# The experts' programs of a graph and mixture-of-experts layer, moved into the block of the node stage before them

**Profile.** How to read it: one execution, slowest core, us unless ns; L and a number is a source line. 1 busy time by engine, 2 the same in 40 slices (tenths; PEclk the granted TensorE clock), 3 DMA queues, 4 the chain that set the end, 5 groups by cost and what they waited for, 6 DMA issues and landing times. The chain is left out here.

```text
span 2828.2 us, 49180 instructions
## 1 busy us (share of the span) xinstructions
PE 2313.9 (82%) x10496; PEld 1678.8 (59%) x10497; DVE 1872.3 (66%) x4161; ACT 1160.5 (41%) x2656; POOL 1164.2 (41%) x1091
## 2 busy tenths in 40 slices
PE   4698688887877887527999999442999999999997
PEld 3455455555555655416777777331776666777765
DVE  6556488987988888698999998752333444333343
ACT  5344366766767766623444334220111111111111
POOL 1377577777777777303111110474111111111111
PEclk9899799998999999858999999555999999999999
DMA  7779888999988988405999997783122222222221
GB/s 227 216 255 306 264 268 286 300 290 271 319 288 275 298 285 279 138 35 190 297 296 292 294 292 239 240 285 125 31 34 34 34 34 33 33 33 34 34 34 23
DMA packets 301522, 533.07 MB, mean 188 GB/s; under 512 B 47615, under 2 KB 182716, under 8 KB 288620
## 3 DMA queue, kind: packets, MB, share of 16 engines
q1 hardware_dynamic: 227532, 288.31, 33.0%
q0 software_dynamic: 58736, 135.68, 18.8%
q10 hardware_dynamic: 15152, 108.04, 9.9%
HBM read 347.22 MB, written 184.62 MB: 188 GB/s over the span
## 5 line engine op out<-in xcount | busy, mean ns | idle before, releaser
L585 POOL DMA_INDIRECT msg<-htab,big x784 | 753.3, 961 | 280.4 <-issue 235.7
L1099 PE MATMUL banks<-big,onehotT 128*128 x1760 | 504.9, 412 | 41.9 <-DVE eprod L1231 38.8
L2013 POOL DMA_INDIRECT out<-big,node x105 | 163.3, 1555 | 707.7 <-DVE big L2118 700.5
L1563 PE MATMUL banks<-msg,onehot 128*128 128x264 f32 x1760 | 422.4, 394 | 15.0 <-DVE msg L1518 6.9
L2066 PE MATMUL banks<-w,big 128*128 x1680 | 381.5, 380 | 2.4 <-DVE big L2109 2.4
L1099 PEld LDWEIGHTS banks<-big,onehotT 128*128 128x128 f32 x1760 | 316.7, 201 | 111.8 <-issue 71.8
L2044 PE MATMUL banks<-big 128*128 x840 | 379.8, 595 | 0.4 <-issue 0.2
L1231 DVE TENSOR_TENSOR eprod<-banks,enc 128x528 f32<-128x528 f32 x440 | 306.5, 705 | 110.5 <-PE banks L1099 59.0
L1563 PEld LDWEIGHTS banks<-msg,onehot 128*128 128x128 f32 x1760 | 327.0, 191 | 85.2 <-issue 30.5
L2066 PEld LDWEIGHTS banks<-w,big 128*128 128x128 f32 x1680 | 320.3, 191 | 90.9 <-issue 52.4
L2114 DVE TENSOR_TENSOR big<-banks,big 128x256 f32<-128x256 f32 x105 | 44.6, 424 | 396.3 <-PE banks L2066 396.3
(11 more groups left out here) (326 smaller groups left out, 2915.5 us busy)
## 6 DMA issues: line engine op xcount, KB each, us to landing
msg<-mtab SPq DMA_DIRECT2D x440, 264.0 KB, 3.6
mtab<-msg ACTq DMA_DIRECT2D x98, 1056.0 KB, 5.8
dl_all<-dlrows SPq DMA_DIRECT2D x110, 256.0 KB, 6.4
big<-xs SPq DMA_DIRECT2D x105, 132.5 KB, 2.1
msg<-htab,big POOLq DMA_INDIRECT x784, 4.0
big<-in_w1t SPq DMA_DIRECT2D x8, 1024.0 KB
w<-in_w2t SPq DMA_DIRECT2D x8, 1024.0 KB, 12.6
att_cols<-attr_parts SPq DMA_DIRECT2D x330, 24.0 KB
```

What stands on the lines that cost most here:

```text
L585: nc.gpsimd.indirect_dma_start(msg[:, slot, k, :], None, htab, bass.IndirectOffsetOnAxis(ap=src[:, t:t + 1], axis=0)).then_inc(gathered, 16)
L1099: last = nc.tensor.matmul(hdst_ps[b][:, e, :], onehotT[:, s % 2, 2 * k + e, :], hrows[:, bass.ds(blk[k], 1), :].rearrange("p o n -> p (o n)"),
L1563: last = nc.tensor.matmul(bank(mine[k]), onehot[:, s, 2 * k + e, :], msg[:, s, 2 * k + e, :], start=False, stop=(e == 1), skip_group_check ...
```

**Timings so far.**

| what | value |
|---|---|
| median of 3 executions | 2827.68 us (2824.49 to 2830.18) |
| the profiled execution | 2829.91 us, span 2828.2 us |
| TensorE busy | 2313.9 us, 82% of the span |
| VectorE busy | 1872.3 us, 66% |
| ScalarE busy | 1160.5 us, 41% |
| GpSimd busy | 1164.2 us, 41% |
| granted TensorE clock, mean | 0.914 |
| chain that ended last: L2066, L2044 (matmuls of the experts) | 13% and 13% of the span |

**Task.**

```python
xn = _layernorm(x, axis=-1)
x = x + gnn(xn, ...) + mix(xn, ...)
x = x + ffn(_layernorm(x, axis=-1)[None], ...)[0]

# ffn
gate_scores = jnp.einsum('bsd,ed->bse', x, Wg) + bg
topk_scores, topk_idx = jax.lax.top_k(gate_scores, 2)
topk_probs = jax.nn.softmax(topk_scores, axis=-1)
combine = jnp.sum(topk_probs[..., None] * jax.nn.one_hot(topk_idx, E, dtype=x.dtype), axis=-2)
for e in range(8):
    h = jax.nn.relu(jnp.einsum('bsd,hd->bsh', x, W1[e]) + b1[e])   # 256 -> 1024
    y = jnp.einsum('bsh,dh->bsd', h, W2[e]) + b2[e]                # 1024 -> 256
    out = out + combine[..., e:e + 1] * y
```

**Change tried.** The experts' five programs are appended to the node stage's five, in the same block. The meeting at the end of the node stage and the block that clears its semaphores after it go; the 26 semaphores of the node stage are cleared at the end of the kernel, together with those of the experts. In place of the meeting, engines wait by name: SyncE for the tile table (`tiles_ready`) and for all scattered rows, TensorE for the table and the weights, VectorE for the table and the first bias. GpSimd no longer waits for its scatters. The first bias (`b1t`, 32 KB) is loaded early in the node stage. The second (`b2`, broadcast to 1 MB) is loaded behind the first tile of `xs` instead of ahead of it, and VectorE waits for it at its first use.

```diff
@@ finish_and_route
+        tiles_ready, bias1_in = sem("tiles_ready"), sem("expert_bias1_in")
+        bias1 = sb("bias1", [P, EXPERTS, HIC])
         block = ctx.enter_context(nc.Block())
...
             load(1)
+            sp.dma_start(bias1[:], b1t).then_inc(bias1_in, 16)
             sp.dma_start(out[NN * P:NP, :], c.zeros[:]).then_inc(pad_out, 16)
...
                 if n + 2 < PARTS:
                     root(n + 2)
-            pool.wait_ge(scattered, 16 * TOPK * NN)
...
-            V.tensor_copy(row_of_tile[:], expert_f[:])
+            V.tensor_copy(row_of_tile[:], expert_f[:]).then_inc(tiles_ready, 1)
+
+        run_experts(nc, c, block, sb, sem, xs, out, space, w1, w1_in, w2, w2_in, bias1, bias1_in, b2, expert_row, row_of_tile,
+                    scattered, tiles_ready)
@@ run_experts
-        block = ctx.enter_context(nc.Block())
...
-        @block.sync
-        def _(sp):
-            sp.dma_start(bias1[:], b1t).then_inc(bias_in, 16)
+    @block.sync
+    def _(sp):
+        sp.wait_ge(tiles_ready, 1)
+        sp.wait_ge(scattered, 16 * TOPK * NN)
+
+        def load_bias():
             sp.dma_start(bias2.rearrange("p e d -> p (e d)"),
                          b2.rearrange("e d -> (e d)").rearrange("(o n) -> o n", o=1).broadcast_to([P, EXPERTS * D])
                          ).then_inc(bias_in, 16)
...
+        def load(t, s, i):
+            row = sp.value_load(row_of_tile[0:1, bass.ds(t, 1)], min_val=0, max_val=NO_TILE)
+            if again(t, R):
+                sp.wait_ge(y_ready, t - R + 1)
+            sp.dma_start(x[:, s, :], xs[bass.ds(row, P), :]).then_inc(x_in[s], 16)
+            if isinstance(t, int) and t == 0:
+                load_bias()
...
+    @block.tensor
+    def _(pe):
+        pe.wait_ge(tiles_ready, 1)
+        pe.wait_ge(w1_in, 16 * EXPERTS)
+        pe.wait_ge(w2_in, 16 * EXPERTS)
...
         @block.vector
-            dve.wait_ge(bias_in, 32)
+        dve.wait_ge(tiles_ready, 1)
+        dve.wait_ge(bias1_in, 16)
...
+            dve.wait_ge(y_made, t + 1)
+            if isinstance(t, int) and t == 0:
+                dve.wait_ge(bias_in, 16)
```

More of the change, by code:

```diff
@@ L1623, with finish_and_route @@
 assert FIRST == tuple(sum(SIZES[:n]) for n in range(PARTS + 1)) and FIRST[-1] == NN
-def finish_and_route(nc, c, acc, ytab, out, gate_w, gate_b, w1t, w1, w1_in, w2t, w2, w2_in, xs, expert_row, row_of_tile):
+def finish_and_route(nc, c, acc, ytab, out, gate_w, gate_b, w1t, w1, w1_in, w2t, w2, w2_in, xs, expert_row, row_of_tile,
+                     space, b1t, b2):
     with ExitStack() as ctx:
@@ L1963, in _ @@
             done(V.tensor_scalar(expert_f[:], expert_f[:], float(NO_TILE), None, ALU.add))
-            V.tensor_copy(row_of_tile[:], expert_f[:])
[L1967 to L1986, removed]
-        block = ctx.enter_context(nc.Block())
-        xT_ps = [c.ps[0][:, 0:D], c.ps[7][:, 0:D]]
-        h_ps, hT_ps = [c.ps[1], c.ps[2]], [c.ps[3], c.ps[4]]
-        y_ps = [c.ps[5][:, 0:D], c.ps[6][:, 0:D]]
-        @block.sync
-        def _(sp):
-            sp.dma_start(bias1[:], b1t).then_inc(bias_in, 16)
@@ new lines, in _, with run_experts @@
+            V.tensor_copy(row_of_tile[:], expert_f[:]).then_inc(tiles_ready, 1)
+        run_experts(nc, c, block, sb, sem, xs, out, space, w1, w1_in, w2, w2_in, bias1, bias1_in, b2, expert_row, row_of_tile,
+                    scattered, tiles_ready)
+def run_experts(nc, c, block, sb, sem, xs, out, space, w1, w1_in, w2, w2_in, bias1, bias1_in, b2, expert_row, row_of_tile,
+                scattered, tiles_ready):
+    R = 4
+    pieces = Pieces(space)
+    own1 = sb("own_bias1", [P, 2, HIC])
+    bias2 = pieces.take(EXPERTS * D).rearrange("p (e d) -> p e d", e=EXPERTS)
+    x, y = (pieces.take(R * n).rearrange("p (s n) -> p s n", s=R) for n in (XW, D))
+    xT = pieces.take(2 * D).rearrange("p (s n) -> p s n", s=2)
+    h, hT = pieces.take(HIDDEN), pieces.take(HIDDEN)
+    node = sb("node9", [P, R], I32)
+    bias_in = sem("expert_bias_in")
+    x_in = [sem(f"x9_in{s}") for s in range(R)]
+    added, = gather_semaphores(c, 1)
+    node_ready, y_step = sem("node9_ready"), sem("y9_step")
+    xT_made, xT_ready, h_made, h_ready = sem("x9T_made"), sem("x9T_ready"), sem("h9_made"), sem("h9_ready")
+    hT_made, hT_ready, y_made, y_ready = sem("h9T_made"), sem("h9T_ready"), sem("y9_made"), sem("y9_ready")
+    own1_ready = sem("own_bias1_ready")
+    xT_ps = [c.ps[0][:, 0:D], c.ps[7][:, 0:D]]
+    h_ps, hT_ps = [c.ps[1], c.ps[2]], [c.ps[3], c.ps[4]]
+    y_ps = [c.ps[5][:, 0:D], c.ps[6][:, 0:D]]
+    @block.sync
[3 more added lines that the diff above has]
+        def load_bias():
@@ L1997, in _ @@
                          ).then_inc(bias_in, 16)
[L1999 to L2009, removed]
-                if again(t, 1):
[L2011 to L2028, removed]
-                for k in range(KC):
[L2030 to L2088, removed]
@@ L2090, in _ @@
-        @block.vector
-        def _(dve):
-            V = nc.vector
-            dve.wait_ge(bias_in, 32)
[L2095 to L2107, removed]
-                        b = 4 * n + k
-                        last = V.tensor_scalar(hT[:, b * P:(b + 1) * P], hT_ps[n][:, k * P:(k + 1) * P],
-                                               own1[:, s % 2, b:b + 1], 0.0, ALU.add, ALU.max)
-                    last.then_inc(hT_ready, 1)
-                V.tensor_copy(node[:, s:s + 1], x[:, s, XW - 1:XW]).then_inc(node_ready, 1)
-                dve.wait_ge(y_made, t + 1)
-                V.tensor_tensor(y[:, s, :], y_ps[s % 2], bias2[:, bass.ds(e, 1), :].rearrange("p o n -> p (o n)"),
-                                ALU.add).then_inc(y_step, 1)
-                dve.wait_ge(y_step, t + 1)
-                dve.wait_ge(node_ready, t + 1)
-                V.tensor_scalar(y[:, s, :], y[:, s, :], x[:, s, bass.ds(e + D, 1)], None, ALU.mult).then_inc(y_ready, 1)
-            pipeline(dve, MT, [(0, bias_relu)], R)
@@ new lines, in load, with _, add_rows @@
+        def load(t, s, i):
[5 more added lines that the diff above has]
+                load_bias()
+        pipeline(sp, MT, [(0, load)], R)
+    @block.gpsimd
+    def _(pool):
+        def add_rows(t, s, i):
+            if again(t, 1):
+                pool.wait_ge(added, 16 * t)
+            wait_apart(pool, y_ready, t + 1, c.passed)
+            nc.gpsimd.indirect_dma_start(
+                out, bass.IndirectOffsetOnAxis(ap=node[:, s:s + 1], axis=0), y[:, s, :], None,
+                compute_op=ALU.add).then_inc(added, 16)
+        pipeline(pool, MT, [(0, add_rows)], R)
+        pool.wait_ge(added, 16 * MT)
@@ new lines, in _, with turn_x, expert, hidden @@
+    @block.tensor
[3 more added lines that the diff above has]
+        pe.wait_ge(w2_in, 16 * EXPERTS)
+        def turn_x(t, s, i):
+            pe.wait_ge(x_in[s], 16 * (i + 1))
+            if again(t, 2):
+                pe.wait_ge(xT_ready, t - 1)
+            for k in range(KC):
+                last = nc.tensor.transpose(xT_ps[s % 2][:, k * P:(k + 1) * P], x[:, s, k * P:(k + 1) * P], c.ident[:])
+            last.then_inc(xT_made, 1)
+        def expert(t):
+            return pe.value_load(expert_row[0:1, bass.ds(t, 1)], min_val=0, max_val=EXPERTS - 1)
+        def hidden(t, s, i):
+            e = expert(t)
+            pe.wait_ge(xT_ready, t + 1)
+            for n in range(2):
+                lo = n * 512
+                if again(t, 1):
+                    pe.wait_ge(h_ready, 2 * t - 1 + n)
+                for k in range(KC):
+                    last = nc.tensor.matmul(h_ps[n][:], xT[:, s % 2, k * P:(k + 1) * P],
+                                            w1[:, bass.ds(e, 1), k, lo:lo + 512].rearrange("p o n -> p (o n)"),
+                                            start=(k == 0), stop=(k == KC - 1))
+                last.then_inc(h_made, 1)
+        def turn_h(t, s, i):
+            for n in range(2):
+                pe.wait_ge(h_ready, 2 * t + n + 1)
+                if again(t, 1):
+                    pe.wait_ge(hT_ready, 2 * t - 1 + n)
+                for k in range(4):
+                    lo = (4 * n + k) * P
+                    last = nc.tensor.transpose(hT_ps[n][:, k * P:(k + 1) * P], h[:, lo:lo + P], c.ident[:])
+                last.then_inc(hT_made, 1)
+        def output(t, s, i):
+            e = expert(t)
+            if again(t, 2):
+                pe.wait_ge(y_ready, t - 1)
+            for k in range(HIC):
+                if k % 4 == 0:
+                    pe.wait_ge(hT_ready, 2 * t + k // 4 + 1)
+                last = nc.tensor.matmul(y_ps[s % 2], hT[:, k * P:(k + 1) * P],
+                                        w2[:, bass.ds(e, 1), k, :].rearrange("p o n -> p (o n)"),
+                                        start=(k == 0), stop=(k == HIC - 1))
+            last.then_inc(y_made, 1)
+        pipeline(pe, MT, [(0, turn_x), (2, turn_h), (1, hidden), (2, output)], R)
@@ new lines, in _, with copy_xT, copy_h @@
+    @block.scalar
+    def _(act):
```

(47 more changed lines are left out.)

**Outcome.** Change in run time: -0.27%.

| what | before | after |
|---|---|---|
| median of 20 executions | 2828.39 us | 2819.57 us |
| span of the profiled execution | 2828.2 us | 2815.2 us |
| ratio after to before | | 0.9973, 95% interval 0.9965 to 0.9981 |

The kernel became faster by 0.27% (0.19% to 0.35%), which is 7.6 us. (The two medians in the table are 8.8 us apart; the text goes by the ratio and its interval.) The forecast was 10.8 us, 2816.9 us in a range from 2811.0 to 2822.5.

A forecast was written before the change was run, and what follows sets the result against it. The prediction took TensorE to bound the expert stage, so only the seam and the end count: 12.3 - 1.5 = 10.8 us, and 2827.7 - 10.8 gives 2816.9 us, range 2811.0 to 2822.5.

The forecast's parts named there:

- The expert stage keeps its length: Expert stage: TensorE, busy 115.00 of 115.00 us, bounds it, so the change gains only the earlier start less what the end adds.
- Of the 16.2 us between the last scatter and the first load, about 4 us are landing, and 12.3 us go: Seam between the stages: SyncE still waits about 4 us for rows to land; the other 12.3 us are saved.
- The 12 us are the meeting and the clearing block: Seam: about 12 us are the meeting at the block's end and the clearing block, SyncE seeing 1.8 us in the latter.
- First load to first product costs nothing more: Start of the expert stage: nearly all 5.4 us from first load to TensorE's first matmul stay; the step counts 0 us.
- 26 more clears at the end cost 1.5 us: End of the kernel: clearing 26 more semaphores costs 1.5 us, bounded by the clearing block's 1.8 us.
- The strongest way to the other side: Seam: quiet time is code fetching or GpSimd's drain and stays; 2 to 3 us added, 2830 us; no separate chance given.

**Why the prediction was right, and which term was too large.**

The main cause first. The kernel became 0.27% faster because no engine waits any longer for GpSimd's drain at the seam of the two stages. In the trace of before that drain took 8.06 us, after the scattered rows had already landed, and all five engines met behind it. (The drain is an instruction at the end of each engine's program in a block, ahead of the meeting.) With this drain left out of the kernel before, and the 0.04 us one of the clearing block, both meetings and all else kept, the ratio was 0.9973 (0.9960 to 0.9985), the same as that of the whole change (0.9973, 0.9965 to 0.9981).

- **The expert stage keeps its length, so the change is worth the shift of its start less what it adds at the end.** Right. From TensorE's first large product to the last add it was 846.54 us before and 846.66 us after.
- **Of the 16.2 us between the last scatter and the first load, about 4 us are landing, and 12.3 us go.** This is the term that was mis-sized: 9.84 us went, and 6.35 us stayed. The landing was read as over at about 1951 us, at the end of a row of 3 us. In steps of 1 us the DMA engines still moved rows at 35 GB/s from 1951 to 1952 us and at 5 GB/s from 1952 to 1953 us, and GpSimd's wait had passed by 1953.0 us, 5.8 us after the last scatter's end. In the kernel after, SyncE's wait passed 5.5 us after it, and reading the tile's row and issuing the load took 0.8 us more. This step holds 2.5 of the 2.9 us by which the sum was too large.
- **The 12 us are the meeting and the clearing block.** Right that it was these two, but they make 10.3 us, and the cause was seen coarsely: 8.06 us are the drain, 1.9 us the clearing block, and 0.3 us the meeting's semaphores (with no drain, GpSimd reached the end of its program at 1954.9 us and all had passed at 1955.2 us). The forecast took the meeting's price as one number and didn't ask which engine arrived last, and by which instruction.
- **First load to first product costs nothing more.** Right: 6.65 us before, 6.69 us after. With the bias loads alone moved it was 6.68 us, and the ratio was 1.0001 (0.9990 to 1.0013). It is a zero in which two things offset. Tile 0 no longer waits for the 1 MB bias and is turned early, but tile 1 still does, and TensorE needs it before its first large product. With that bias behind the third tile the product came 2.6 us sooner (in one execution).
- **26 more clears at the end cost 1.5 us.** Nearly right: the end grew by 1.79 us, for 44 clears in place of 16 at 63 ns each. They were 28 more and not 26, since the change adds two semaphores. With the clears alone moved, the seam gave 2.04 us, the end took 1.71 us, and the ratio was 1.0000 (0.9989 to 1.0011).
- **The strongest way to the other side: the quiet time belongs to code fetching or to GpSimd's drain, and stays.** Half of it (8.06 of 16.2 us) did belong to the drain, but it didn't stay. Without a block's end there is no drain at this place. The one at the end of the kernel took 6.19 us both before and after. Put back into the kernel after with no other engine waiting for it, a drain lasted 26.2 us and the kernel was still at 0.9962 (0.9947 to 0.9977) of before. Code fetching is ruled out as the cause, since the kernel without the drain still entered a new block and had the whole gain.

The terms as measured: 9.84 - 0.04 - 0.12 - 1.79 = 7.89 us, against 7.6 us by the ratio and a forecast of 10.8 us. The measured time of 2819.57 us lies in the stated range, which left room for a gain as small as 5.2 us.

How much of the drain's 8 us is due to its standing behind the wait isn't settled. With that wait given to SyncE, GpSimd drained while the rows were landing, and one profile shows the first load 4.3 us sooner after the last scatter (11.91 us), but the ratio was 0.9998 (0.9987 to 1.0010), which doesn't confirm a gain of that size.

**What to carry to other kernels.**

At a meeting of engines, look up the instructions of each engine at that line: who arrives last, and what it does there. The meeting of engines that were ready was cheap (0.3 us here); the one behind GpSimd's indirect DMAs cost what GpSimd's drain took (8.06 us here), and a wait by name for the rows themselves avoided it, as did a meeting without that drain where the rows' own semaphore has been waited for. Count a landing to the wait that passes, not to the edge of a coarse row of DMA traffic (2 us apart here), and charge the clears that move to the end at 63 ns each.

**What the runs showed of the hardware.**

At the end of the small clearing block between the stages of the kernel before, where no engine had work left, the engines' drains took:

```profile
L98 SPq DRAIN  x1: 7/7/7, 1961.5 to 1961.5; - x1
L98 ACTq DRAIN  x1: 14/14/14, 1961.5 to 1961.5; - x1
L98 DVEq DRAIN  x1: 19/19/19, 1961.5 to 1961.5; - x1
L98 PEldq DRAIN  x1: 13/13/13, 1961.5 to 1961.5; - x1
L98 POOLq DRAIN  x1: 40/40/40, 1963.1 to 1963.1; - x1
```

GpSimd isn't the only engine with long drains. At the ends of other stages of the kernel before TensorE drained for 4.10 us and VectorE for 7.09 us:

```profile
L1969 PEldq DRAIN  x1: 4097/4097/4097, 2810.7 to 2810.7; - x1
L1297 DVEq DRAIN  x1: 7087/7087/7087, 1266.9 to 1266.9; - x1
```

What sets GpSimd's drain behind the scatters apart is that it took 8.06 us although their landing had been waited for: 8.064 us in the kernel before, 8.069 us with the clears alone moved, 8.064 us with the bias loads alone moved. It then ended 14.1 us after the last scatter's end in the kernel before. In two kernels it began while the scatters still ran and ended 9.7 us after the last one: put alone into the kernel after, and in the kernel before with the wait for the scatters given to SyncE. At the end of the kernel, where the landing had been waited for too, it took 6.188 us behind 105 adds, and nearly as much (6.193 us) in the kernel after, which had 98 scatters more since its last drain. So it didn't grow with the number of DMAs since the last one. What it waits for is not shown.

The Trainium skill, page "VectorE: DVE Perf Modes", section "The DRAIN you can't avoid", describes the drains of the runtime's preamble and postamble around a kernel as about 12 ns and constant, on all five engines. The drains here stand at the ends of the kernel's own blocks. The idle ones above, 7 to 40 ns, are of that size; the 8.06 us of GpSimd are not.

The scatters of before took 2.5 us at least, 2.8 us in the median and 7.3 us at most from issue to landing. The longest fits the last one, issued at 1945.63 us, for which GpSimd's wait had passed by 1953.0 us. The Trainium skill, page "DMA: Bandwidth & Descriptors", section "Anatomy of one DMA — SWDGE (gpsimd) path", puts a fixed cost of about 2.0 us on such a DMA, most of it the write receipt from the target memory. The minimum and the median agree roughly; the longest does not, and for it the measurement decides.
